# Attention: q's projections ahead of the turn, v's pieces in slots 2 to 10, score pieces from slot 13

### What does this kernel compute?

```python
qkv = jnp.einsum('btc,fc->btf', x, W_qkv)
q, k, v = jnp.split(qkv, 3, axis=-1)          # each (B, H, T, D) after a reshape
att = jnp.einsum('bhqd,bhkd->bhqk', q, k) / jnp.sqrt(jnp.float32(D))
att = jnp.where(causal[None, None], att, -jnp.inf)
att = jax.nn.softmax(att, axis=-1)
out = jnp.einsum('bhqk,bhkd->bhqd', att, v)
```

### What was edited?

The q projections are done right behind k's, ahead of slot 0; v's four pieces go from slots 6, 9, 12, 14 to slots 2, 5, 8, 10; the next weights, which follow them, from slots 15 to 18 to slots 11 to 14; the 48 score pieces, which were spread over slots 19 to 45, are spread from slot 13 on.

```diff
--- before.py
+++ after.py
@@ -617,9 +617,8 @@
 
     STACKED = [("q", (0, 1, 2)), ("k", (0,)), ("k", (1, 2))]
     RQ = 4
-    Q_SLOTS = [0, 1]
-    V_SLOTS = [6, 9, 12, 14]
-    FIRST_SCORES = 19
+    V_SLOTS = [2, 5, 8, 10]
+    FIRST_SCORES = 13
 
     STEPS = [(c, j, max(c * C, j * P), (c + 1) * C - max(c * C, j * P))
              for c in range(NC) for j in range((c + 1) * C // P)]
@@ -641,12 +640,12 @@
 
 
     SLOTS = 4
-    FIRST = MAKE_V[:NC]
+    FIRST = MAKE_V[:2 * NC]
 
     def slots(weights):
 
         at = [[] for _ in range(NS * SLOTS)]
-        for slot, piece in zip(Q_SLOTS + V_SLOTS, MAKE_V[NC:]):
+        for slot, piece in zip(V_SLOTS, MAKE_V[2 * NC:]):
             at[slot].append(piece)
         if weights:
             for n, piece in enumerate(WEIGHTS):
```

### Where does the old version spend its time?

How to read it: one execution, slowest core, us unless ns; L and a number is a source line. 1 busy time by engine, 2 the same in 40 slices (tenths; PEclk the granted TensorE clock), 3 DMA queues, 4 the chain that set the end, 5 groups by cost and what they waited for, 6 DMA issues and landing times. The chain is left out here.

```text
span 986.5 us, 11463 instructions
## 1 busy us (share of the span) xinstructions
PE 751.1 (76%) x3670; PEld 429.8 (44%) x3685; DVE 682.1 (69%) x1412; ACT 415.9 (42%) x613; POOL 541.4 (55%) x383
## 2 busy tenths in 40 slices
PE   2554555788889898898888898986727889888864
PEld 0222224556455465464554554643214445544431
DVE  3999994372965836738649467495213999999993
ACT  2333332105425235235153352543414677777753
POOL 3968854104746727647549385584741256555542
PEclk9999999859989789799899998997759899999996
DMA  6334452506023042050150320660004111120000
GB/s 194 86 99 142 141 171 76 128 2 160 0 58 94 11 119 54 12 131 9 30 154 12 78 63 13 168 263 8 12 27 144 43 57 52 54 65 22 23 21 33
DMA packets 43822, 74.70 MB, mean 76 GB/s; under 512 B 9453, under 2 KB 20871, under 8 KB 43639
## 3 DMA queue, kind: packets, MB, share of 16 engines
q1 hardware_dynamic: 38375, 59.85, 20.5%
q0 software_dynamic: 5392, 14.16, 5.7%
HBM read 31.63 MB, written 16.92 MB: 49 GB/s over the span
## 5 line engine op out<-in xcount | busy, mean ns | idle before, releaser
L860 POOL TENSOR_TENSOR attn_probs<-attn_probs 128x2048 f32<-128x2048 f32 (+3 forms) x80 | 259.6, 3244 | 128.4 <-ACT attn_probs L1012 73.6
L1012 ACT ACTIVATE attn_probs<-attn_scoresT 128x1024 f32<-128x1024 f32 (+1 forms) x192 | 149.6, 811 | 194.6 <-DVE attn_scoresT L1101 139.7
L906 PE MATMUL attn_work<-attn_k_stack,attn_q_stack 96*128 96x512 f32 (+3 forms) x384 | 143.9, 441 | 29.2 <-DVE attn_part_max L1062 13.0
L884 PE MATMUL attn_work<-xT,attn_w 128*128 128x512 f32 x576 | 150.8, 417 | 1.3 <-DVE attn_w L1052 1.3
L1062 DVE CUSTOM_DVE_ANT_0 attn_work<-attn_work,attn_mask_keys 128x128 f32<-128x128 f32 (+3 forms) x256 | 122.0, 499 | 26.5 <-PE attn_work L906 26.1
L884 PEld LDWEIGHTS attn_work<-xT,attn_w 128*128 128x128 f32 x576 | 115.1, 203 | 34.9 <-issue 9.8
L906 PEld LDWEIGHTS attn_work<-attn_k_stack,attn_q_stack 96*128 96x128 f32 x384 | 77.3, 207 | 119.6 <-DVE attn_part_max L1062 47.8
L961 PE MATMUL attn_scoresT<-attn_q_stack,attn_k_stack 98*128 98x512 f32 (+3 forms) x384 | 107.6, 374 | 20.7 <-ACT attn_probs L1012 19.8
L1453 PE MATMUL feed_gu<-xT,feed_xT 128*128 128x352 bf16 x512 | 84.1, 319 | 24.9 <-DVE feed_gu_sb L1357 24.9
L1101 DVE TENSOR_TENSOR attn_scoresT<-attn_scoresT,attn_mask_queries 128x256 f32<-128x256 f32 x128 | 54.2, 434 | 65.3 <-PE attn_scoresT L961 65.2
L923 PE MATMUL attn_outT<-attn_probs,attn_v 128*32 128x512 f32 (+3 forms) x768 | 91.3, 552 | 5.8 <-ACT attn_out_copy L1025 3.3
(11 more groups left out here) (115 smaller groups left out, 1156.6 us busy)
## 6 DMA issues: line engine op xcount, KB each, us to landing
attn_q_stack<-attn_qk SPq DMA_DIRECT2D x96, 128.0 KB, 2.5
attn_k_stack<-attn_qk POOLq DMA_DIRECT2D x64, 128.0 KB, 4.7
h_scratch<-prep_hid SPq DMA_DIRECT2D x16, 256.0 KB, 2.1
attn_k_stack<-attn_qk SPq DMA_DIRECT2D x32, 128.0 KB, 3.9
attnT_scratch<-attn_attnT SPq DMA_DIRECT2D x16, 256.0 KB, 2.6
feed_attn_in<-attnT_scratch SPq DMA_DIRECT2D x16, 256.0 KB, 2.8
feed_h_in<-h_scratch SPq DMA_DIRECT2D x16, 256.0 KB, 3.1
out_dram<-feed_y SPq DMA_DIRECT2D x16, 256.0 KB, 2.0
```

What stands on the lines that cost most here:

```text
L860: pool.tensor_tensor(sums_at(s), sums_at(s), probs[:, PROBS_SLOT[s], :, 0:nq], ALU.add).then_inc(probs_added, 1)
L884: mm = pe.matmul(bank[:, :], w[:, y, wp, kc, :], xT[:, xp, kc, b * S + c * C:b * S + (c + 1) * C], start=(m == 0 and kc == 0), stop=(m == ...
L906: mm = pe.matmul(bank[:, 0:nk], q_stack[b][0:3 * HD, h, t * P:(t + 1) * P], k_stack[b][0:3 * HD, h, k0:k0 + nk], start=True, stop=True)
L1012: act.activation(probs[:, PROBS_SLOT[s], hp * 2:hp * 2 + 2, 0:nq], scoresT[hp][:, :, 0:nq], ACT.Exp, scale=SM_SCALE).then_inc(probs_made, 1)
```

### How fast was the old version?

| | before |
|---|---|
| median of 3 runs | 996.21 us (988.01 to 1002.54) |
| profiled execution | 988.3 us |
| its span | 986.5 us |
| mean granted TensorE clock | 0.919 |
| TensorE matmul busy | 751.1 us (76%) |
| VectorE busy | 682.1 us (69%) |
| GpSimd busy | 541.4 us (55%) |
| ScalarE busy | 415.9 us (42%) |

### Did it help?

Slower: a run takes 2.9% more time than it did.

| | before | after |
|---|---|---|
| median | 997.8 us (988.01 to 1002.54, 4 runs) | 1025.55 us (1021.12 to 1028.48, 4 runs) |
| ratio to before, 95% interval | | 1.0287 [1.0197, 1.0378] |
| span of the profiled execution | 986.5 us | 1026.7 us |
| mean granted TensorE clock | 0.919 | 0.891 |

The kernel is slower by 2.9%, with an interval from 2.0 to 3.8%. The predicted 991 us and its range to 1008 us missed it. Some executions of a kernel fall in a slower state at a lower granted clock: medians here are over all executions, ratios over the fast ones alone.

A forecast was written before the change was run, and what follows sets the result against it. The prediction took VectorE to bound each turn's second part, with GpSimd as second limit. Earlier scores, at most 2.8 us a turn, less the later attention slots, left 0.7 us: 7 x 0.7 = 5 us, giving 991 us, range 974 to 1008.

The forecast's parts named there:

- The long adds: GpSimd's long adds in a turn, from 449.54: begin about 2 us later, absorbed by GpSimd's small idle time.
- the cost of the attention's later slots: Start of each turn: attention's slots start about 6 us later, four reciprocals (3.39 us) ahead of the first mask.
- The scores' start: Score pieces, from 445.64 before: could start 2.8 us earlier with q's stack, but slot 13 estimated at 443 to 445.
- What bounds the turn: Turn's second part: VectorE busy 9.98 us of 10, so how early scores start sets the turn's end.
- the sum: Over seven turns of about 63.9 us: at most 7 x 2.8 = 20 us gained, expected 7 x 0.7 = 5 us.
- The strongest way to a slower kernel: Late exponentials push GpSimd's adds back 4 us or more: 3 us a turn, about 1017 us; slower by over 2%: 0.13.
- TensorE's room: Stretch before the scores: TensorE is full, 10.60 us of 10.60, and gets no room from the move.

### Why was the prediction wrong?

The prediction forecast 991 us, no change within 2%, and the kernel took 1025.55 us, 2.9% more.

Times within a turn are counted here from GpSimd's small operation behind k's projections. "Turns with weights" are the three that also prepare the next weights.

**The main cause.** The changed order puts preparation for the next turn in front of the attention's own chain, on engines that work through their lists in order. In a turn without weights the first exponential starts at 9.3 us in place of 3.9, the first product with v at 16.2 in place of 8.1, and GpSimd's long adds 5.8 us later; TensorE runs idle in between, and its granted clock falls behind that. Three further edits, made one on top of the other, brought the time back; the first two keep q in front, v early and all scores from slot 13. VectorE's reciprocals moved from slot 0 to slot 6: 1014.51 us, ratio to before 1.0243 [1.0162, 1.0324]. On top of that, the 768 KB load of the next weights issued one turn ahead: 995.71 us, 1.005 [1.0011, 1.0089]. On top of both, in turns with weights, the weight pieces back in slots 15 to 18 and the scores from slot 19: 991.2 us, 0.9982 [0.9943, 1.0022]. So the new place of q, of v and of the scores does not by itself cost the 28 us: with the waits in it shortened, the time of before is back.

First, 3.39 us of reciprocals stand ahead of the first masks. They did so before too, but then TensorE had q's projections to do in that time. With them moved, turns without weights take 63.4 us in place of 67.2. Second, v's first copy on ScalarE now stands ahead of the exponentials of slots 4 and 5, and it waits for k's stack, whose DMAs run beside the load of the weights. In the changed kernel this wait was hidden behind the first one in two of the three turns with weights: it took 3.3 to 3.4 us there, and the first product with v still started at 16.2 us. With the reciprocals out of the way it took 7.1 to 7.5 us and these turns stayed at 76.2 us; with the load moved it took 2.1 to 2.4 us and they fell to 70.6. Third, in turns with weights the weight pieces stand among masked steps with score pieces close behind. With all scores back at slot 19 and the weight pieces left among the masks these turns took 70.1 us in place of 75.5, so it is not the weight pieces alone.

Three things stay open. The load was not moved without the reciprocals, so what it costs alone is not known. The third edit moved weight pieces and scores together. And none of the edits was made to the kernel before, in which the first exponential also waits 3.77 us for its mask and v's first copy 2.0 to 5.6 us for k's stack: a part of what they give might be gained there as well, so they do not divide the loss into exact shares.

**The long adds.** The step that failed is the cost of the attention's later slots, and this is the term of it that was mis-sized most. The prediction gave GpSimd's long adds 2 us of delay, absorbed by GpSimd's small idle time. They had 5.8 us in turns without weights and 11.2 in the others (37.3 against 26.1), and GpSimd's idle time ahead of its adds rose by 40 us over the kernel.

**The scores' start.** The prediction said that slot 13 would come 0.6 to 2.6 us before the old start of the scores. The DMAs of q's stack were issued 3.1 us earlier, as reckoned, but slot 13 came at 20.1 us against the old start at 19.5: no gain at all. The prediction had the waits for reciprocals and masks, but not the half clock behind them, at which v's second projection took 4.21 us in place of 2.93.

**What bounds the turn.** The prediction took VectorE as the bound of the second part and said that the start of the scores sets the end. The runs fit that: VectorE is still full there, 10.00 us of 10, and with the reciprocals moved the scores start 3.9 us earlier than in the changed kernel and the maxima are joined 4.1 us earlier. (The long adds come 4.2 us earlier as well, so the runs do not tell the two apart.) But two lengths that it took as fixed grew. In one turn without weights, read row by row, the scores start 0.6 us later, the stretch from there to the join takes 33.4 us in place of 32.1, and behind the join another 1.5 us are lost: 3.5 us in all. The last part is the two small operations that join the maxima, 1.67 and 1.13 us while GpSimd is still adding, in place of 1.18 and 0.19. Over the kernel they cost 10.0 us more, and still do in the kernel of 995.71 us; with the scores back at slot 19 they cost nothing more. So the early scores have a price of their own at the end of the turn, which no term of the sum had.

**What was left out.** The turns with weights are 26 of the 33 us lost in six turns. The prediction reckoned one turn, without weights, and multiplied by seven. Moving the weight pieces from slots 15 to 18 to slots 11 to 14 was in the change and in no term of the sum, and neither was the place of v's copy in ScalarE's queue, nor the granted clock. Its 63.9 us for a turn is also a mean that takes in the first stretch, 52.1 us without attention; the six turns that follow take 65.8.

**The other side.** The strongest way to a slower kernel was named rightly: late exponentials push the adds back by 4 us or more, and those hold up the rest, 3 us a turn, for 1017 us. It had a chance of 0.13, and its time was too low: the six turns lost 5.5 us each in the mean, because of the turns with weights.

**TensorE's room.** "TensorE gets no room from the move" was right about work and missed the loss of cover. In the kernel before with q alone moved to the front, TensorE stood idle 4.40 us at the start of a turn, ran at half clock behind that, and the kernel took 1030.36 us (1.0364 [1.0289, 1.0439]).

### What carries over to other kernels?

Work that seems movable, because nothing waits for its result, may be the cover of somebody's wait: before moving it, read in the timeline what its engine's neighbours do in that time. When pieces move up in lists that several engines go through in order, ask of each what it waits for (a landing, a bank, a mask) and what own work of the chain then stands behind it. Reckon every kind of turn, not the cleanest one: here the loss was nearly four times larger in the turns that also prepared weights (8.7 us against 2.3).

### What did the runs show of the hardware?

The spell at half clock behind an idle stretch can be longer than the stretch. In a turn with weights of the changed kernel, TensorE was busy 1.65 us of 3 from 538.1 us on, and the granted clock was 0.50 from 541.1 to 550.1, with TensorE busy all the time. Such spells are in the kernel before too (0.50 from 397 to 406 us), and they came at other places in each variant, which may be one reason why undoing single parts brought no gain: with q back in slots 0 and 1 the kernel took 1031.18 us, with scores back at slot 19 1032.53 us. The mean granted clock of a kernel doesn't tell its time: with the reciprocals moved to slot 6 the profiled execution had 0.884 and 1014.04 us, the changed kernel's 0.891 and 1028.48 us.

More work can be the faster way. Six superfluous matmuls, 1.56 us, in front of TensorE's wait made a turn without weights 1.6 us shorter in the mean of three (65.6 against 67.2), and the projection behind them took 2.90 us in place of 4.21; the kernel's time did not show it (ratio 1.027 against 1.0287).

VectorE's small operations took longer beside GpSimd's adds. One of 128x32 took 1.13 us with GpSimd adding and 0.19 without, and the longer ones ended 0.04 to 0.05 us behind one of GpSimd's adds.

The landing of one engine's DMAs depends on what another issues. ScalarE's copy that waits for k's stack started at 14.7 to 15.5 us from the turn's small operation with a 768 KB load beside the stack and at 9.2 to 10.4 us without it, in the same kernel (the one with the reciprocals moved).
